# Second graph layer of a two-layer GNN kernel: edges sorted with an early class, gathers beside the forming of their table, one matmul per chunk

**Profile.** How to read it: one execution, slowest core, us unless ns; L and a number is a source line. 1 busy time by engine, 2 the same in 40 slices (tenths; PEclk the granted TensorE clock), 3 DMA queues, 4 the chain that set the end, 5 groups by cost and what they waited for, 6 DMA issues and landing times.

```text
span 1313.7 us, 15681 instructions
## 1 busy us (share of the span) xinstructions
PE 899.0 (68%) x4924; PEld 655.0 (50%) x4924; DVE 708.0 (54%) x2173; ACT 396.2 (30%) x936; POOL 846.6 (64%) x829
## 2 busy tenths in 40 slices
PE   1877638877726978877879995655566556565664
PEld 1644315443414755555544445655555556555553
DVE  5787669665599978877744432323232323232322
ACT  5546607454405866666524420000000000000000
POOL 0077777777787877877710007777777777777773
PEclk9679968999956999898979997677776776777777
DMA  3242222222312222222227881111111111111114
GB/s 93 74 131 77 77 46 76 72 73 76 73 36 73 61 74 77 67 76 75 70 22 234 273 275 51 54 52 52 53 54 53 53 52 54 53 53 52 54 53 73
DMA packets 47256, 103.45 MB, mean 79 GB/s; under 512 B 15485, under 2 KB 26382, under 8 KB 46800
## 3 DMA queue, kind: packets, MB, share of 16 engines
q0 software_dynamic: 33024, 67.69, 19.7%
q1 hardware_dynamic: 13846, 33.16, 8.2%
q10 hardware_dynamic: 308, 1.60, 0.5%
HBM read 71.73 MB, written 30.65 MB: 78 GB/s over the span
## 4 chain that ended last, share of the span: by engine, by line
POOL 39%; PE 13%; issue 12%; DVE 5%; DMA 3%; ACT 0%; POOLq 0%; DVEq 0%; SPq 0%
POOL gathered L358 39%; PE ps L894 5%; PE ps L809 3%; DMA gathered<-z_table,row_of 2%; PE ps L790 1%; PE ps L792 1%; PE ps L814 1%; DVE spare L537 1%; DVE chunk_f L574 1%; PE ps L861 1%; PE ps L871 1%; DVE spare L571 1%; DVE spare L716 1%; DMA gathered<-h_table,row_of 0%; DMA z_table<-spare 0%
## 5 line engine op out<-in xcount | busy, mean ns | idle before, releaser
L358 POOL DMA_INDIRECT gathered<-h_table,row_of x418 | 462.3, 1106 | 200.9 <-issue 121.9
L358 POOL DMA_INDIRECT gathered<-z_table,row_of x405 | 383.5, 947 | 246.6 <-DMA z_table<-spare 123.5
L809 PE MATMUL ps<-gathered,node_hot 128*125 128x128 f32 x1620 | 307.3, 371 | 206.8 <-DMA gathered<-z_table,row_of 206.8
L809 PEld LDWEIGHTS ps<-gathered,node_hot 128*125 128x125 f32 x1620 | 288.0, 277 | 226.1 <-issue 226.1
L423 ACT ACTIVATE place_val_b<-place_hot,code_b 125x128 f16<-125x128 f16 x728 | 315.4, 519 | 281.6 <-DVE place_hot L607 281.6
L641 DVE TENSOR_SCALAR node_hot<-iota_f,key_of 128x250 f32<-128x250 f32 x405 | 152.1, 379 | 357.9 <-PE ps L809 350.4
L814 PE MATMUL ps<-node_hot,gathered 128*128 128x506 bf16 (+1 forms) x1254 | 241.3, 346 | 115.4 <-DMA gathered<-h_table,row_of 89.0
L814 PEld LDWEIGHTS ps<-node_hot,gathered 128*128 128x128 bf16 x1254 | 123.0, 103 | 221.2 <-issue 155.8
L790 PE MATMUL ps<-chunk_hot,place_val_a 125*128 125x405 f16 (+2 forms) x728 | 196.4, 303 | 15.3 <-DVE place_val_a L614 15.3
L792 PE MATMUL ps<-chunk_hot,place_val_b 125*128 125x405 f16 (+2 forms) x728 | 194.5, 299 | 0.0
L611 DVE TENSOR_SCALAR chunk_hot<-iota_h,chunk_f 125x405 f16<-125x405 f16 (+2 forms) x728 | 167.2, 310 | 0.0
(11 more groups left out here) (132 smaller groups left out, 333.2 us busy)
## 6 DMA issues: line engine op xcount, KB each, us to landing
z_table<-spare SPq DMA_DIRECT2D x50, 448.0 KB
gathered<-h_table,row_of POOLq DMA_INDIRECT x418, 2.7
gathered<-z_table,row_of POOLq DMA_INDIRECT x405, 2.5
z_table<-spare SPq DMA_DIRECT2D x50, 52.0 KB
out<-x_sb SPq DMA_DIRECT2D x6, 224.0 KB
h_table<-gathered SPq DMA_DIRECT2D x1, 1092.0 KB
w_table<-spare SPq DMA_DIRECT2D x2, 512.0 KB, 7.6
w_rel<-w_table SPq DMA_DIRECT2D x1, 1024.0 KB, 5.1
```

The costliest lines, as they stand in the source:

```text
L358: pool.indirect_dma_start(place if s == LAST else place.rearrange("p j d -> p (j d)"), None, z_table if s == LAST else h_table, bass.Indir ...
L809: last = T.matmul(psf[0:NP, bass.ds(offs[i] + half * D, D)], node_hot_of[s][:, k % HOTS[s], half * NP:(half + 1) * NP], gathered_of[s][:, ...
```

**Starting point.**

| | us |
|---|---|
| median of 3 runs | 1318.3 |
| lowest and highest | 1313.4, 1319.11 |
| the profiled execution's own time | 1315.57 |
| its span in the profile | 1313.7 |
| POOL busy / PE busy / DVE busy / ACT busy | 846.6 / 899.0 / 708.0 / 396.2 |

**Computes.**

```
h = relu(layernorm(x))
neigh = segment_sum(h[src], dst)
x = x + relu(relu(((1 + eps) * h + neigh) @ W1 + b1) @ W2 + b2)
h = relu(layernorm(x))
W = einsum('rb,bio->rio', coefficients, bases)
out = h @ w_self.T;  out[src] += h[dst] @ W[edge_type]
x = x + out
```

**Patch.**

- The sort of layer two has 20 buckets instead of 13. Edges whose gathered row lies in tiles 0 to 5 (`EARLY_TILES`) and whose output lies in one of the first seven pairs come first, in seven buckets of their own; the rest follows in 13. With the inputs of the reference 6627 edges are early and fill 56 chunks; all 20 buckets fill 403, and the program's number is 410. The sorts of layer one get 77, 131 and 208.
- SP signals `z_parts` once when the z rows of the first six tiles are stored, and again at the end. For each of the first 15 groups of layer two POOL loads a 1 or a 2 (`part_of`, from the last chunk of the group) and waits for that count.
- Before z is formed, SP's queue fills the z rows of tiles 6 to 24 with zeros, a tile for each 20 chunks used: 38 DMAs, 19 MB. The zeros come from a POOL memset of 125x2048 at the start.
- The ring has 13 groups of 4 (52 slots) through all of layer one and 15 groups of 5 (75 slots) in layer two. How far POOL may be ahead, `lag_of`, falls from 13 groups to 4 at the end of layer one, and from 15 to 5 in layer two. Batches are spread over the groups one by one and end at group 19 of 20, 31 of 33 and 47 of 52. `featT` and the hot matrices of the sort lie in `scratch`.
- A chunk of layer two is one f32 matmul with the gathered rows as weights and 250 columns of `node_hot` moving. The sum stands transposed, so at the end ACT copies it into `h2T`, PE transposes 25 tiles, and DVE adds them.

```diff
-SORTS = [(0, 0, 72, 4, 3, 13), (0, 72, 128, 4, 4, 11), (0, 200, 200, 2, 4, 13), (1, 0, 400, 2, 5, 9)]
+SORTS = [(0, 0, 72, 4, 4, 13), (0, 72, 128, 4, 4, 11), (0, 200, 200, 2, 4, 26), (1, 0, 400, 2, 5, 9)]
+EARLY_TILES, EARLY_PAIRS = 6, 7
+CLEAR_EVERY = 20
...
+HOTS = [hots for *_, hots in SORTS]
+PAIRS = [-(-TILES // tiles) for tiles in QUAD]
+BUCKETS = PAIRS[:LAST] + [PAIRS[LAST] + EARLY_PAIRS]
 WIDE = [2 * NP if tiles == 2 else 2 * NP + 2 * 128 for tiles in QUAD]
 LOW_BITS = [8 if tiles == 2 else 9 for tiles in QUAD]
 MOST_BUCKETS = max(BUCKETS)
-RING = [a * b for a, b in zip(GROUP, GROUPS)]
-MOST = [(EP * cols + buckets * (P - 1)) // P for cols, buckets in zip(COLS, BUCKETS)]
-ROUNDS = [-(-most // ring) for most, ring in zip(MOST, RING)]
-CHUNKS = [rounds * ring for rounds, ring in zip(ROUNDS, RING)]
+CHUNKS = [(EP * cols + buckets * (P - 1)) // P for cols, buckets in zip(COLS, BUCKETS)]
+GROUPS = [-(-chunks // group) for chunks, group in zip(CHUNKS, GROUP)]
...
+RING_L = (13, 15)
+SLOTS_L = (GROUP[0], GROUP[LAST])
+assert GROUP[:LAST] == [GROUP[0]] * LAST
+GROUPS_L = (sum(GROUPS[:LAST]), GROUPS[LAST])
+LEAST_LAG = 4
...
+BESIDE = [(0, 0), (0, 19), (0, 31), (0, 47)]
...
+        chunk_flat = scratch[0:EP, 0:BATCH_BUFS * BATCH * WIDEST // 2].bitcast(F16)
...
+        featT = scratch[:, 0:TILES * NP]
...
+        def used_up_to(s, g, lag):
+            l, gg = int(s == LAST), (GROUPS_BEFORE[s] if s < LAST else 0) + g - lag
+            if gg < 0:
+                return CHUNKS_BEFORE[LAST] if s == LAST else 0
+            t = s if l else max(t for t in range(LAST) if GROUPS_BEFORE[t] <= gg)
+            return CHUNKS_BEFORE[t] + members(t, gg if l else gg - GROUPS_BEFORE[t])[-1] + 1
+        def lag_of(s, g):
+            l, gg = int(s == LAST), (GROUPS_BEFORE[s] if s < LAST else 0) + g
+            left = GROUPS_L[0] - gg if l == 0 else 2 * RING_L[1] - (gg - RING_L[1])
+            return min(RING_L[l], max(LEAST_LAG + l, left // 2))
+        def batches_after(s, g):
+            first, last = BESIDE[s]
+            n = COLS[s] // BATCH
+            return tuple(min(n, max(0, h - first) * n // (last - first)) for h in (g, g + 1))
+        def groups_beside(s, group_work, sort_batch):
+            for g in range(BESIDE[s + 1][1]):
+                group_work(s, g)
...
+            sp.wait_ge(zeros_ready, 1)
+            for t in range(EARLY_TILES, TILES):
+                sp.wait_ge(nhot_used, CLEAR_EVERY * (t + 1 - EARLY_TILES))
+                for p0, p1 in PARTS:
+                    sp.dma_start(z_rows[p0:p1, t, :], zeros_z[p0:p1, :]).then_inc(z_cleared, 16)
+            sp.wait_ge(z_cleared, 32 * (TILES - EARLY_TILES))
...
+                if t == EARLY_TILES or t == TILES - 1:
+                    stored = EARLY_TILES if t == EARLY_TILES else TILES
+                    for q in range(Z_BUFS):
+                        sp.wait_ge(z_stored[q], 32 * (-(-(2 * stored - q) // Z_BUFS)))
+                    sp.sem_inc(z_parts, 1)
...
+            pool.memset(zeros_z[:, :], 0.0).then_inc(zeros_ready, 1)
             pool.wait_ge(h_stored, 64)
             for s in range(NSORT):
+                pool.wait_ge(decoded, s + 1)
                 if s == LAST:
-                    for q in range(Z_BUFS):
-                        pool.wait_ge(z_stored[q], 32 * (-(-(2 * TILES - q) // Z_BUFS)))
-                pool.wait_ge(decoded, s + 1)
-                for k in range(CHUNKS[s]):
-                    slot = k % RING[s]
-                    if k % GROUP[s] == 0:
-                        if k >= RING[s]:
-                            pool.wait_ge(nhot_used, RING[0] + CHUNKS_BEFORE[s] + k + GROUP[s] - RING[s])
-                        elif s and k < RING[s - 1]:
-                            pool.wait_ge(nhot_used, RING[0] + CHUNKS_BEFORE[s] - RING[s - 1] + min(k + GROUP[s], RING[s - 1]))
-                    place = gathered_of[s][:, slot]
-                    pool.indirect_dma_start(
-                        place if s == LAST else place.rearrange("p j d -> p (j d)"), None, z_table if s == LAST else h_table,
-                        bass.IndirectOffsetOnAxis(ap=row_of[s][:, k:k + 1], axis=0)).then_inc(got[s][slot // GROUP[s]], 16)
+                    pool.wait_ge(part_ready, 1)
+                for g in range(GROUPS[s]):
+                    used = used_up_to(s, g, lag_of(s, g))
+                    if s == LAST and g < RING_L[1]:
+                        part = pool.value_load(part_of[0:1, g:g + 1], min_val=1, max_val=2)
+                        pool.wait_ge(z_parts, part)
+                        pool.sem_inc(part_seen, 1)
+                        pool.wait_ge(part_seen, g + 1)
+                    elif s == LAST and g == RING_L[1]:
+                        pool.wait_ge(z_parts, 2)
+                    if used:
+                        pool.wait_ge(nhot_used, used)
+                    for i, k in enumerate(members(s, g)):
+                        place = gathered_of[s][:, ring_group(s, g) * GROUP[s] + i]
+                        pool.indirect_dma_start(
+                            place if s == LAST else place.rearrange("p j d -> p (j d)"), None, z_table if s == LAST else h_table,
+                            bass.IndirectOffsetOnAxis(ap=row_of[s][:, k:k + 1], axis=0)).then_inc(
+                                got[int(s == LAST)][ring_group(s, g)], 16)
...
+            act.wait_ge(self_added, 13)
+            act.wait_ge(nhot_used, sum(CHUNKS))
+            for g, (a0, a1) in enumerate(groups):
+                n = min(2, a1 - a0) * NP
+                nc.scalar.copy(h2T[:, a0 * NP:a1 * NP].rearrange("p (b n) -> p b n", n=n),
+                               ps[:, g, 0:(a1 - a0) * D].rearrange("p (b c) -> p b c", c=min(2, a1 - a0) * D)[:, :, 0:n]
+                               ).then_inc(sumT_ready, 1)
...
-                own(V.tensor_copy(bucket_h[:, cs], scr0))
+                if s == LAST:
+                    early = spot_i[:, cs]
+                    own(V.tensor_scalar(scr1, dst_i[:, cs], float(DIV_MUL), None, ALU.mult))
+                    own(V.tensor_scalar(scr1, scr1, DIV_SHIFT, None, ALU.logical_shift_right))
+                    own(V.scalar_tensor_tensor(scr1, scr1, -float(TILES), dst_i[:, cs], ALU.mult, ALU.add))
+                    V.tensor_scalar(early, scr1, float(EARLY_TILES), None, ALU.is_lt)
+                    own(V.tensor_scalar(bucket_h[:, cs], scr0, float(EARLY_PAIRS), -float(EARLY_PAIRS), ALU.is_lt, ALU.mult))
+                    own(V.tensor_tensor(early, early, bucket_h[:, cs], ALU.mult))
+                    own(V.scalar_tensor_tensor(bucket_h[:, cs], scr0, float(EARLY_PAIRS), early, ALU.add, ALU.add))
+                else:
+                    own(V.tensor_copy(bucket_h[:, cs], scr0))
...
+                    own(V.tensor_copy(offs, row_ps))
+                    own(V.tensor_scalar(part_of[:, :], offs[:, 0:RING_L[1], GROUP[s] - 1], 1, None, ALU.bitwise_and))
+                    V.tensor_scalar(part_of[:, :], part_of[:, :], 1.0, None, ALU.add).then_inc(part_ready, 1)
+                    V.tensor_scalar(offs, offs, 0xFF00, None, ALU.bitwise_and).then_inc(bucket_off_ready, 1)
...
-            dve.wait_ge(nhot_used, RING[0] + sum(CHUNKS))
+            groups_rest(LAST, node_hots)
             for g, (a0, a1) in enumerate(groups):
+                dve.wait_ge(sum_turned, g + 1)
                 V.tensor_tensor(x_sb[:, a0:a1, :], x_sb[:, a0:a1, :],
-                                psf[0:NP, a0 * D:a1 * D].rearrange("p (t d) -> p t d", d=D), ALU.add).then_inc(out_ready, 1)
+                                ps[0:NP, (g - 1) % 8, 0:(a1 - a0) * D].rearrange("p (t d) -> p t d", d=D),
+                                ALU.add).then_inc(out_ready, 1)
...
-                    for half in range(2 if s == LAST else 0):
-                        last = T.matmul(psf[0:NP, bass.ds(offs[i] + half * D, D)],
-                                        node_hot_of[s][:, k % HOTS[s], half * NP:(half + 1) * NP], gathered_of[s][:, k, :],
-                                        start=False, stop=False, skip_group_check=True)
+                pe.wait_ge(got[int(s == LAST)][ring_group(s, g)], gathered_by(s, g))
+                for i, k in enumerate(members(s, g)):
+                    pe.wait_ge(nhot_ready, CHUNKS_BEFORE[s] + k + 1)
+                    rows = gathered_of[s][:, ring_group(s, g) * GROUP[s] + i]
+                    if s == LAST:
+                        last = T.matmul(psf[:, bass.ds(offs[i], WIDE[s])], rows,
+                                        node_hot_of[s][:, k % HOTS[s], :], start=False, stop=False, skip_group_check=True)
...
-            for t in range(TILES):
-                T.matmul(psf[0:NP, t * D:(t + 1) * D], h2T[:, t * NP:(t + 1) * NP], wsT[:, :], start=False, stop=False,
-                         skip_group_check=True)
-            rounds_rest(LAST, add_up)
+            for t in range(0, TILES, 2):
+                n = min(2, TILES - t) * NP
```

(48 more changed lines are left out.)

94 lines of the change are left out of this document (49 added, 45 removed).

**After the run.** The edit saved 2.2% of the run time.

The kernel before took 1314.6 us as the median of ten runs on the same chips, the changed one 1284.7 (1282.2 to 1289.0). The ratio is 0.978, with a 95% interval of 0.976 to 0.980: faster by 30 us. The forecast was 1276 us in a range of 1259 to 1301, a gain of 42 us over the profiled execution of before.

A forecast was written before the change was run, and what follows sets the result against it. POOL's issuing of gathers bounds the kernel. Last gather issued: 718.8 + 3.6 + 512.9 + 10.5 + 4 + 1 = 1250.8, before 1294.7; gain 43.9 - 1.6 = 42.3, so 1273.3, as a median 1276 us, range 1259 to 1301.

The forecast's parts named there:

- a wait for part two: Sign in layer two that the forecast is wrong: POOL waits for the second z signal; none was expected.
- Start of layer two: POOL's first gather from the z table: at 718.8 us instead of 788.15, before any shift by layer one.
- Shift by layer one: Delay of layer two's start: +3.6 us, from -2.5 (fewer chunks), -2.8 (`row_of` wait) and +8.9 (ranking).
- Register loads: Load, two short instructions and a wait on POOL before 15 groups: 0.7 us each, 10.5 taken (0 to 20).
- POOL beside a busy DVE in layer two: Gathers slowed by dense DVE work: 4 us (0 to 22), plus 1 between the layers (0 to 2.8).
- z stores: Stores sharing DMA engines with gathers: 5 us later at most, hidden behind POOL's early chunks, so 0.
- rival B: Slower: gathers draw out z-store landings, z ends x us later, part two comes last; gain gone at x = 50; chance 0.05.
- Zero fill: 38 DMAs of 19 MB beside layer one: 0 us, covered by PE's slack; otherwise 19 x 3 us.
- PE and the single matmul: Layer two: same PE work within 2%, below POOL's 6.25 us per group; PE starts about 795 and catches up.
- Tail: After the last gather: ACT copy, transposes, handovers, less a shorter last PE group; about +1.6 us (0.5 to 4).
- Rival A: Dearer gathers during overlap and catch-up in layer two: 40 us instead of 5, time 1290 to 1311; chance 0.13.
- C: No overlap: first signal or register wait holds POOL until z is complete; 1340 us; chance 0.03.

The follow-up runs named there:

- e6: The change with five staging slots for z instead of four, and smaller rings to make room: 1290.5 us, ratio 0.981 to before.
- e5: The change with the zero fill of a tile every 10 chunks instead of 20: 1288.0 us, ratio 0.977 to before.
- e7: The change with layer two's chunk as two matmuls of 128 columns again and no transposes at the end: 1289.4 us, ratio 0.980 to before.

**Why the prediction came out as it did.**

The direction, the place of the gain and the price of a gather held; the gain was 30 us against 42 by the medians, and 34.8 against 42.3 in the profiles. In the profiles the terms that were too small add up to 24 us (14.3 in layer one, 9.4 for the second signal) and those too large to 16 (loads, busy DVE, tail), so the sum came out nearer than its parts, which is luck. One sign that the prediction named for being wrong, a wait for part two, did appear, and the z stage was 9.5 us longer where it had allowed 5. By its steps:

- *Start of layer two.* Right: from the first z store the first signal took 27.0 us, as the rows gave (718.8 - 692.55 = 26.3).
- *Shift by layer one.* This is the step that failed in size: +3.6 foreseen, +17.9 measured. The ranking was right (8.9 foreseen, 9.7 measured), and so was the ring: it never filled. The wait for `row_of` fell by 0.6 and not 2.8, since the one at the first boundary grew to 6.9. The rest, about 10 us, is mostly gathers held up outside the ranking, in the third sort beside the runs of line 701; I had taken their sum as fixed. The first sort's gathers lost 9.1 us for 2.9 and the second's 15.6 for 19.8, and POOL began 1.7 us earlier (66.7 for 68.4). For the third sort the runs exclude the spread of the batches and the fill, and leave the part of the program open. Another 1.4 us lies between the last gather of layer one and the first z store (710.49 - 680.15 - 0.95 = 29.4 us, 27.9 before). There the first linear maps ran slower: the second pair of L959 took 1.88 us where its like took 1.70 before, and the second L949 2.07 where it took 1.14. The granted clock was 0.73 from 690 to 711 us, and 0.83 at the same place before (674 to 693). In the 9 us ahead of it PE was busy for 3.7 at a clock of 0.50, before for 4.3 at 0.78, as batches were still left there. That these batches kept the clock up is argued and not shown.
- *Number and price of gathers.* Right: 1.25 us each, 410 of them.
- *Register loads.* 10.5 foreseen, 0 measured.
- *POOL beside a busy DVE in layer two.* 4 + 1 foreseen, 0 measured: all 410 gathers together lasted 0.7 us above normal. DVE was also less dense than foreseen, busy for 31.6 of the 45 us from 815 to 860 and for 30% of the time afterwards, not for 90 us on end. The full-instruction lock of the Trainium skill ("SBUF — State Buffer", on the shared port pair) does not show beside the one-input f32 compares of layer two. Beside the one-input f16 runs of layer one gathers did stand.
- *z stores.* 5 us at most foreseen and hidden; 9.5 measured and not hidden. Since loads and hots cost nothing, the early chunks were gone at 805.9, and the second signal became the last wait. This is rival B's mechanism at x = 9.5 instead of 50: the copies waited for slots. B had a longer landing as its cause; a fifth slot would have given such landings more room and gained nothing (e6), which speaks for throughput.
- *Zero fill.* 0 foreseen. Nothing in the third sort, but the fill can lengthen the wait for `row_of` in layer one (e5).
- *PE and the single matmul.* Right: no part in the time (e7), though PE began layer two at 818.6 us and not near 795, since the z stage before it ended later.
- *Tail.* +1.6 foreseen, +0.7 measured. Its 0.65 us for four transposes and 0.4 for handovers came from no row; the 25 transposes took 3.21 us together.

Rival A did not occur in layer two, though its cause, DVE holding up POOL, is what made layer one longer. C is out: the overlap is worth 57 to 60 us.

**What to carry to other kernels.**

Where one engine issues all gathers, first count its free time, then ask which instructions of another engine stop it, a run of short ones without a wait between them as well as a long one; splitting the ranking was worth 6 to 10 us where the whole change brought 30. When work is moved beside a stage that uses its DMA engines at 0.9, expect it to lengthen that stage (here by 8 to 10 us for 13 us of engine time), so size the moved part to cover the longer stage, not the old one. A signal in two parts gains only up to the second: check which of both the work runs out at.

**Not expected.**

- Over the stretch of 62 us with z stores and gathers of 512 bytes together, the DMA engines' busy share did not rise over 0.93 (297 GB/s).
- A register load, two short instructions and a semaphore wait on POOL between gathers left the gap at 0.30 us.
- A gather held up by DVE lasted about as long as what it stood beside: 16.35 us beside a two-input scan of 16.88, and 2.28 beside a run of eight one-input f16 compares of 1.98. The 410 gathers beside one-input f32 compares of 128x250, most of which come one or a few at a time, lost 0.7 us in all.
- The same program's third sort was held up for 36 us in one execution and 45 in another, outside the ranking, and the executions took 1280.75 and 1295.2 us.
